# Adjacency loads in half-height transfers, spread weight loads, and a new order of the steps of the last four tiles

## The edit

An adjacency transfer now carries 16 rows of a column quarter instead of 32, and each queue alternates between its two quarters. The eight weight transfers are issued one for each of the first eight tiles instead of four for each of the first two, with a semaphore for each matrix, and their four turns on VectorE follow tiles 5, 6, 9 and 10 instead of 3 to 6. The fold of the counts comes in the second tile of a pair at c = 1, not in the first at c = 6. On VectorE the last four tiles are written out, with the edge steps put between the sums, statistics and scales of the tiles; the hooks on TensorE move with them.

```diff
--- before.py
+++ after.py
@@ -262,7 +262,7 @@
         cps = pb("cps", [P, H])
         fy = cps[:, P:2 * P]
 
-        names = """calm_done pairs_in last_pairs_in w_in bias_in f_bias_in const_pool const_dve consts_done plain_done last_zeroed
+        names = """calm_done pairs_in last_pairs_in w_in0 w_in1 bias_in f_bias_in const_pool const_dve consts_done plain_done last_zeroed
             xh_done diff_done xl_done0 xl_done1 w_turned keys_done adjv1_in adjv2_in
             cast_a cast_d mask_free maskT_done mm_done y_done fold_ready folded fold_used
             count_done var_done std_done shift_done norm_done count_out
@@ -295,9 +295,10 @@
         def times(ap, n):
             return ap.unsqueeze(1).to_broadcast([ap.shape[0], n, ap.shape[1]])
 
-        def load_quarter(queue, t, a):
-            queue.dma_start(adjf[R * a:R * (a + 1), t % AB, :, :],
-                            adj_tiles[t, :, :, AW * a:AW * (a + 1)]).then_inc(S[f"adj_in{t % AB}"], 16)
+        def load_quarter(queue, t, a, k):
+            queue.dma_start(adjf[R * a + R // 2 * k:R * a + R // 2 * (k + 1), t % AB, :, :],
+                            adj_tiles[t, R // 2 * k:R // 2 * (k + 1), :, AW * a:AW * (a + 1)])\
+                .then_inc(S[f"adj_in{t % AB}"], 16)
 
         def chunk(ap, i):
 
@@ -315,8 +316,9 @@
             if t >= AB:
                 queue.wait_ge(S["cast_a"], t - AB + 1)
                 queue.wait_ge(S["cast_d"], min(t - AB + 1, DT))
-            for a in range(2 * half, 2 * half + 2):
-                load_quarter(queue, t, a)
+            for k in range(2):
+                for a in range(2 * half, 2 * half + 2):
+                    load_quarter(queue, t, a, k)
 
         def load_x(queue, i, half=None):
             p = slice(0, P) if half is None else slice(half * P // 2, (half + 1) * P // 2)
@@ -346,12 +348,11 @@
             for t in range(3, 5):
                 load_half(sp, t, 0)
 
-            def load_weights(w):
-
-                for a in range(A):
-                    sp.dma_start(wraw[R * a:R * (a + 1), w, :].rearrange("p (j n) -> p j n", n=P),
-                                 (Wq, Wk)[w][:, P * a:P * (a + 1)].rearrange("(j r) n -> r j n", r=R))\
-                        .then_inc(S["w_in"], 16)
+            def load_weights(w, a):
+
+                sp.dma_start(wraw[R * a:R * (a + 1), w, :].rearrange("p (j n) -> p j n", n=P),
+                             (Wq, Wk)[w][:, P * a:P * (a + 1)].rearrange("(j r) n -> r j n", r=R))\
+                    .then_inc(S[f"w_in{w}"], 16)
 
             def load_biases():
                 for w, src in enumerate((bq, bk)):
@@ -362,11 +363,11 @@
             for t in range(T):
                 if t + 5 < T:
                     load_half(sp, t + 5, 0)
-                if t < 2:
-                    load_weights(t)
-                if t == T - 4:
+                if t < 2 * A:
+                    load_weights(t // A, t % A)
+                if t == 2 * A:
                     load_biases()
-                if t == T - 2:
+                if t == T - 3:
                     sp.wait_ge(S["count_done"], len(BATCH))
                     sp.dma_start(count_dram.rearrange("(p t) o -> p (t o)", p=P), count[:, :])\
                         .then_inc(S["count_out"], 16)
@@ -486,7 +487,7 @@
                     .then_inc(S["xl_done1"], 1)
 
             def cast(t, segments):
-                act_e.wait_ge(S[f"adj_in{t % AB}"], 16 * A * (t // AB + 1))
+                act_e.wait_ge(S[f"adj_in{t % AB}"], 16 * 2 * A * (t // AB + 1))
                 if t >= MB:
                     act_e.wait_ge(S["mask_free"], t - MB + 1)
                 for q in segments:
@@ -547,7 +548,7 @@
                     cast(t + 3, range(A))
                     if t + 6 < T:
                         load_half(act_e, t + 6, 1)
-                if t == T - 1:
+                if t == T - 2:
                     a.activation(warm[:, 1:2], self_col[:, :], ACT.Exp)
                     edge_exps()
                     a.activation(warm[:, 2:3], self_col[:, :], ACT.Sqrt)
@@ -760,28 +761,32 @@
                 first_low(t, C - 1)
 
             PE_HOOKS = {
-                (12, 6): [lambda: edge_slots(0, C1, "f_act1_done", "f_slot1_done")],
-                (13, 3): [first_edges],
-                (13, 6): [lambda: edge_slots(C1, EC + 1, "f_act2_done", "f_slot2_done")],
-                (14, 0): [second_edges],
-                (14, 2): [spread_edges],
-                (15, 3): [lambda: edge_heads(0), lambda: edge_heads(1)],
-                (15, 5): [lambda: edge_sums(0, 6)],
-                (15, 7): [lambda: edge_sums(6, 12)],
+                (11, 7): [lambda: edge_slots(0, C1, "f_act1_done", "f_slot1_done")],
+                (12, 2): [first_edges],
+                (13, 2): [lambda: edge_slots(C1, EC + 1, "f_act2_done", "f_slot2_done")],
+                (13, 4): [second_edges],
+                (13, 6): [spread_edges],
+                (14, 3): [lambda: fold_parts(len(BATCH) - 1)],
+                (14, 5): [lambda: edge_heads(0)],
+                (14, 6): [lambda: edge_heads(1)],
+                (14, 7): [lambda: edge_sums(0, 4)],
+                (15, 0): [lambda: edge_sums(4, 8)],
+                (15, 1): [lambda: edge_sums(8, 12)],
+                (15, 2): [lambda: edge_sums(12, 14)],
+                (15, 4): [over_heads],
+                (15, 6): [edge_rows],
+                (15, 7): [lambda: edge_sums(14, 15)],
             }
             for t in range(2, T):
                 ready(t)
                 for c in range(C):
                     for hook in PE_HOOKS.get((t, c), ()):
                         hook()
-                    if t % OG == 0 and c == 6:
+                    if t % OG == 1 and c == 1 and t < T - 1:
                         fold_parts(t // OG)
                     high(t, c)
                     ins = low(t, c)
                 ins.then_inc(S["mm_done"], 1)
-            edge_sums(12, 15)
-            over_heads()
-            edge_rows()
             edge_sums(15, T)
             row_means()
 
@@ -868,7 +873,7 @@
                 setup(v.tensor_tensor(act[:, 0:EC], pr[:, :, 0], pr[:, :, 1], ALU.not_equal))
 
             def cast(t, segments):
-                dve.wait_ge(S[f"adj_in{t % AB}"], 16 * A * (t // AB + 1))
+                dve.wait_ge(S[f"adj_in{t % AB}"], 16 * 2 * A * (t // AB + 1))
                 for q in segments:
                     ins = v.tensor_scalar(by_word(t, q), columns(t, q), 1.0, 0.0, ALU.is_equal, ALU.add,
                                           accum_out=parts[:, t, q:q + 1])
@@ -911,11 +916,13 @@
 
             tiles = Chain(dve, S["dve_tile"])
 
-            def plain_rows(t):
+            def plain_sums(t):
                 dve.wait_ge(S["mm_done"], t + 1)
                 dve.wait_ge(S["count_done"], 1 + next(n for n, (lo, hi) in enumerate(BATCH) if lo <= t < hi))
                 v.scalar_tensor_tensor(out=yy[:, t, :], in0=xs[:, t, :], scalar=kx[:, t:t + 1], in1=ps[t % PB][:, :],
                                        op0=ALU.mult, op1=ALU.add).then_inc(S["y_done"], 1)
+
+            def plain_stats(t):
                 dve.wait_ge(S["y_done"], t + 1)
                 tiles(v.bn_stats(stats[:, t, :], yy[:, t, :]))
                 tiles(v.bn_aggr(mv[:, t, :], stats[:, t, :]))
@@ -1014,6 +1021,10 @@
                                             op0=ALU.add, op1=ALU.mult))
                 v.tensor_tensor(hot[:, lo:hi, :], times(iota_f[:, 1:SL + 1], hi - lo), wide(slot[:, lo:hi], SL),
                                 ALU.is_equal).then_inc(S[done], 1)
+
+            def slots_found():
+                dve.wait_ge(S["f_compact_done"], 1)
+                v.tensor_copy(ffound[:, :], cps[0:SL, 0:3]).then_inc(S["f_found_done"], 1)
 
             def edges_found():
                 v.tensor_copy(total[:, :], eb[:, EC:EC + 1])
@@ -1063,7 +1074,7 @@
             def turn_weights(n):
 
                 w, half = n // 2, slice(2 * (n % 2), 2 * (n % 2) + 2)
-                dve.wait_ge(S["w_in"], 16 * A * (w + 1))
+                dve.wait_ge(S[f"w_in{w}"], 16 * A)
                 v.transpose(wT[:, w, half, :].rearrange("p i (j r) -> p i j r", r=R),
                             wraw[:, w, :].rearrange("p (j b i) -> p i j b", b=R, i=HT)[:, half])\
                     .then_inc(S["w_turned"], 1)
@@ -1112,11 +1123,14 @@
                 fast(v.scalar_tensor_tensor(out=fd, in0=ftot[:, 2:3], scalar=1.0, in1=fm[:, :], op0=ALU.add,
                                             op1=ALU.subtract))
 
-            def finish_rows():
-                row = fq[:, 2, :]
+            row = fq[:, 2, :]
+
+            def join_edges():
                 fast(v.tensor_scalar(fq[:, 0, :], fg[:, 0, :], fd, None, ALU.mult))
                 dve.wait_ge(S["f_edges_done"], 1)
                 fast(v.tensor_tensor(fq[:, 1, :], ea[:, 0:P], fq[:, 0, :], ALU.add))
+
+            def finish_rows():
                 dve.wait_ge(S["f_y_done"], 1)
```

(64 more changed lines are left out.)

## The program it belongs to

```python
q = (x[sub] @ Wq.T + bq).reshape(-1, 8, 64)
k = (x[obj] @ Wk.T + bk).reshape(-1, 8, 64)
att = ((q * k).sum(-1) / 8).T
scores = zeros(8, n, n); scores[:, sub, obj] = att      # sub, obj: the pairs
scores = where(adj == 0, -inf, scores)
scores[:, i, i] = 1e-07
attn = softmax(scores, axis=2)
y = (attn.sum(axis=0) / 8) @ x
out = layernorm(x + y)
```

## The kernel as it stood

| what | before |
| --- | --- |
| time, median of 3 runs | 176.76 us (175.0 to 177.09) |
| time of the profiled execution | 173.9 us, span 172.1 us |
| PE, DVE, ACT busy, share of the span | 82%, 64%, 42% |
| PE busy, 30 to 40 us | 6.42 of 10 us |
| PE busy, 55 to 73 us, DMA rate there | 15.34 of 18 us, 244 GB/s |
| PE busy, 73 to 125 us | 52.00 of 52 us |
| PE busy, 128 to 145 us, granted clock there | 11.15 of 17 us, 0.84 |
| PE busy, 153 to 172 us, granted clock there | 3.79 of 19 us, 0.59 |

### Its profile

One profiled execution on the slowest core, in us unless ns is written; L12 is line 12 of the kernel. 1 busy time (PEld: TensorE's weight loads), 2 busy tenths in 40 slices (PEclk: granted clock), 3 DMA queues, 4 the chain that ended last, 5 costly groups with the idle time before them and its releaser, 6 DMA issues.

```text
span 172.1 us, 2596 instructions
## 1 busy us (share of the span) xinstructions
PE 140.3 (82%) x850; PEld 65.2 (38%) x850; DVE 109.3 (64%) x337; ACT 72.4 (42%) x174; POOL 82.5 (48%) x89
## 2 busy tenths in 40 slices
PE   7988999685999999399999999999989609983200
PEld 2433334232444444144444444446434207552100
DVE  4397799656685950499998776579652982337500
ACT  0475586356678200677267765570220310501100
POOL 1777778777777777777777775000000330000020
PEclk9999999997899999999999999999999975996555
DMA  5999999999999999888977998031002020000100
GB/s 156 251 299 328 386 315 199 192 236 229 194 231 223 189 329 261 204 205 240 235 179 232 245 216 246 1 118 38 0 4 122 15 80 4 0 4 0 67 15 0
DMA packets 19177, 27.92 MB, mean 162 GB/s; under 512 B 4268, under 2 KB 8748, under 8 KB 19160
## 3 DMA queue, kind: packets, MB, share of 16 engines
q1 hardware_dynamic: 11304, 17.00, 39.2%
q10 hardware_dynamic: 5200, 10.49, 24.3%
q0 software_dynamic: 2656, 0.23, 1.7%
HBM read 23.45 MB, written 4.27 MB: 161 GB/s over the span
## 4 chain that ended last, share of the span: by engine, by line
PE 42%; DMA 20%; DVE 15%; ACT 10%; issue 4%; SPq 3%; POOLq 1%; ACTq 1%; DVEq 0%
PE ps L596 18%; PE ps L602 17%; DMA adjf<-in_adj_dram 12%; DMA xs<-in_x_dram 8%; ACT mask L493 5%; DVE area L1141 3%; DVE maskT L888 2%; PE cps L669 2%; ACT xh L480 2%; SPq L299 1%; DVE yy L917 1%; ACT xl L485 1%; DVE stats L920 1%; PE ea L650 1%; PE cps L631 1%
## 5 line engine op out<-in xcount | busy, mean ns | idle before, releaser
L400 POOL DMA_INDIRECT adjv<-in_adj_dram,key_i x79 | 77.8, 985 | 27.1 <-issue 23.8
L596 PE MATMUL ps<-xh,maskT 128*128 128x512 f16 x256 | 76.4, 385 | 2.5 <-DVE maskT L888 1.9
L602 PE MATMUL ps<-xl,maskT 128*128 128x512 f16 x256 | 76.0, 383 | 1.0 <-ACT xl L485 0.5
L493 ACT ACTIVATE mask<-adjf 128x512 f16<-128x512 f32 x58 | 36.7, 644 | 16.5 <-DMA adjf<-in_adj_dram 16.4
L602 PEld LDWEIGHTS ps<-xl,maskT 128*128 128x128 bf16 x256 | 25.0, 99 | 32.9 <-ACT xl L485 1.8
L596 PEld LDWEIGHTS ps<-xh,maskT 128*128 128x128 f16 x256 | 23.9, 99 | 32.2 <-DVE maskT L888 4.0
L888 DVE STREAM_TRANSPOSE maskT<-mask 128x1024 f32<-128x1024 f32 x16 | 19.9, 1242 | 17.3 <-ACT mask L493 17.0
L506 ACT ACTIVATE yb<-yy,shift,rstd 128x512 f32<-128x512 f32 x16 | 13.0, 814 | 17.1 <-DVE shift L927 17.1
L917 DVE SCALAR_TENSOR_TENSOR yy<-xs,kx,ps 128x512 f32<-128x512 f32 x16 | 11.9, 742 | 10.9 <-PE ps L602 10.2
L400 POOL DMA_INDIRECT fg<-in_x_dram,fi x2 | 2.3, 1130 | 30.0 <-DVE fsub_i L1023 29.7
L500 ACT ACTIVATE std<-mv 128x1 f32<-128x1 f32 x16 | 3.2, 202 | 31.4 <-DVE mv L922 25.8
(11 more groups left out here) (160 smaller groups left out, 89.4 us busy)
## 6 DMA issues: line engine op xcount, KB each, us to landing
adjf<-in_adj_dram ACTq DMA_DIRECT2D x32, 256.0 KB
adjf<-in_adj_dram SPq DMA_DIRECT2D x32, 256.0 KB
out_dram<-yb SPq DMA_DIRECT2D x7, 512.0 KB, 4.3
xs<-in_x_dram ACTq DMA_DIRECT2D x3, 512.0 KB, 15.4
xs<-in_x_dram SPq DMA_DIRECT2D x3, 512.0 KB, 16.2
adjv<-in_adj_dram,key_i POOLq DMA_INDIRECT x79
yy<-in_L_gnn_Wq_dram SPq DMA_DIRECT2D x4, 256.0 KB
yy<-in_L_gnn_Wk_dram SPq DMA_DIRECT2D x4, 256.0 KB
```

Source lines behind the costliest of these rows:

```text
L400: pool.indirect_dma_start(out=out_, out_offset=None, in_=table, in_offset=bass.IndirectOffsetOnAxis(ap=index, axis=0)).then_inc(S[done], 16)
L493: ins = a.activation(by_word(t, q), columns(t, q), ACT.Copy, accum_out=parts[:, t, q:q + 1])
L596: ins = mm(ps[t % PB][:, :], maskT[:, t % TB, c, :, b], xh[:, 2 * c + b, :], start=(c == 0 and b == 0), stop=False)
L602: ins = mm(ps[t % PB][:, :], maskB[:, t % TB, c, :, b], xl[:, 2 * c + b, :], start=False, stop=(c == C - 1 and b == 1))
```

## Timing with the edit

The kernel now needs 13.9% more time.

The changed kernel takes 199.22 us (median of 4 runs, 197.48 to 201.99) against 175.88 us for the kernel before: 1.139 times as long, 95% interval 1.121 to 1.158. The profiled execution took 201.99 us, the longest of the four; its span is 200.1 us, against 172.1 us before.

What follows compares the result with a forecast made beforehand. TensorE was taken to bound the middle from 73 us, 6.9 us a tile. Terms -2.7 + 1 + 1 - 3.4 made about -4 us, overlapping waits another 1.5 off: 171.3 us, range 164.5 to 176.5.

Steps and rivals of the forecast that it cites:

- the price of the small transfers: Adjacency transfers of 16 rows: only their doubled issues were charged, 1 us on; no row says they move faster than 32.
- the counter-case: Up to 70 us, small transfers and their issues slow the saturated stretch some 5%, 3.5 us: 179 us; chance of slower 0.11.
- 2.7 us off: Front, 55 to 73 us: six of eight weight transfers go behind tile 7's adjacency, removing TensorE's standstill of 2.7 us.
- my terms for those parts: Whole change without the doubled issues: 2.7 us off at the front, 1 us on for tail waits, 3.4 us off behind last matmul.
- The issue term: ScalarE at 37 to 52 us: twice as many adjacency issues, about 0.45 us each, 0.9 us a tile; 1 us on.
- The wait for the turned rows: Tail, before L650: TensorE's wait of 5.8 us would still be 4 to 5 us under the new order.
- the new wait for the flags at the hook in tile 11: TensorE at (11, 7): flags come after a weight turn of 2.07 us and a later fold; about 2.5 us of new wait.
- from the last sum to the last row: Behind the last matmul: 6.35 us become about 2.6; the scatter may wait 0.4 us for the last store; 3.4 us off.
- 1 us for its waits: Tail ahead of the last sum: the turned-row wait and new wait at (11, 7) together put 1 us on.
- The 1.5 us that I took off for overlapping waits: Whole kernel: waits that overlap give back another 1.5 us beyond the summed terms.

## Review

### Why the prediction was wrong

I forecast 171.3 us and a gain; the kernel became slower, 199.2 us. The step that failed is the price of the small transfers. I charged them only with their issue time, 1 us, and the transfer itself with nothing, on the ground that no row says that 16 rows move faster than 32. Whether they move slower I asked only in the counter-case, where I gave them 3.5 us. They cost 28 us: put alone on the kernel before, they took it from 175.6 to 203.3 us. In the changed kernel they cost 32 us, as it took 166.9 us with 32-row transfers put back.

**The main cause.** A transfer that writes 16 neighbouring partitions makes each adjacency packet slower in a stretch where the DMA engines are the limit. Put alone on the kernel before, the transfers took its DMA rate from 40 to 55 us down from 218 to 144 GB/s, with the engines as busy. It is the place of writing, shown from both sides: with the same pieces read and every second partition written, the 2 KB packets went from a median of 180 to 115 ns; with every second row read and 16 neighbours written they stayed at 180 ns, and the kernel at 201.3 us. It is not the number of transfers: as many of the same size, with 32 rows and two row blocks each, took 173.2 us. The order of the transfers is a small part: with the two halves of a quarter one behind the other the kernel took 197.5 instead of 203.3 us. The Trainium skill, page SBUF — State Buffer, section Door 1: The DMA port swizzle, says that four neighbouring partitions and those 32 further share a port and that bandwidth goes by the ports reached, 104 GB/s measured for 16 partitions and 189 for 32. The traces agree in direction, by a factor of 1.5 (144 against 218 GB/s, two queues at work); they do not show ports, and a set of 16 scattered partitions that reaches few ports was not tried, so why neighbours are slow stays open.

**How it became time.** ScalarE waited 41.0 us for adjacency instead of 16.4, TensorE 21.2 us for masks instead of 1.9, and the adjacency became 48% of the chain that ended last, where it had been 12%. Up to about 140 us every tile came late, so all that the change gained at the front was gone before it could count. TensorE also ran slower behind its waits: after the one of 9.1 us a pair of matmuls took 0.85 us instead of 0.43, from 139 to 143.5 us, and its busy time in the whole run rose from 140.3 to 147.7 us.

**The front without it.** I took 2.7 us off because fewer weights would stand ahead of tile 7's adjacency, and put 1 us on for the doubled issues. With 32-row transfers put back the changed kernel took 166.9 us, 8.7 us under the kernel before, where my terms for those parts made 5.1 us. TensorE's gap of 2.7 us between 55 and 73 us did close (18.00 of 18 us busy), and in the way that I said: tile 7's mask was turned at 61.3 us instead of 71.2. A like wait of 2.60 us at the fold at 40.7 us closed too, and that term was missing: I had seen the fold move in the diff and counted nothing for it. A wait of 1.02 us for a mask came in its place, but the matmuls behind it no longer ran at 0.85 us a pair instead of 0.43 (granted clock from 40 to 55 us 0.89 before, 1.00 then), so it was worth about 3 us. The issue term cannot be read there, as that kernel has no doubled issues. Where they are doubled with 32 rows no loss is to be seen in the time (173.2 us).

**The tail.** The waits came as I said. The wait for the turned rows is 3.7 us, where I said 4 to 5 (5.8 before); the new wait for the flags at the hook in tile 11 is 2.3 us, where I said 2.5; from the last sum to the last row it is 2.63 us, where I said 2.6 (6.35 before). The stretch ahead of the last sum I had wrong. In the profiled executions of the two kernels, 165.3 and 172.1 us, the one with 32-row transfers put back is 6.0 us ahead in tile 6, only 3.0 us ahead at the last sum and 6.8 us at the end. I charged that stretch 1 us for its waits; it lost 3.0, as TensorE was busy 77.5 us in it instead of 74.3. The edge steps that I took off behind the last sum moved ahead of it, onto TensorE: 10 of its matmuls stand behind that sum now, where 38 did. So a gain near the one forecast came of a front that I had put too low and a loss that I had put too low, and that is luck. The 1.5 us that I took off for overlapping waits had no row behind it.

### What to carry to other kernels

Before splitting a transfer, write down which partitions it writes, not only its bytes: here 128 KB over 32 partitions were as good as 256 KB, and 128 KB over 16 neighbours cost 16% of the kernel. When DMA engines are the limit, compare the time of a packet before and after; a busy share near 1 in both kernels hides that the bytes per us have fallen by a third. And time the parts of a bundled change apart: here a gain of 5% was hidden behind one line that cost three times as much.

### What the runs showed of the hardware

Slow packets are not slow alone: in the changed kernel the 512 B weight packets had a median of 62 ns and the 4 B completions 19 ns; with 32-row transfers put back in it, and the weights still spread, they had 42 and 11 ns. The 4 KB packets, of x to 64 or 128 partitions at a time and of the output, kept their median, 167 against 165 ns. Putting the 16-row halves of a quarter next to each other in the queue brought back only 4 to 6 of 28 us. An issue that writes every second partition took 621 ns on ScalarE's queue, one to neighbours 450 ns, so a kernel whose DMA was as fast as before (212 GB/s) still lost 5%, with ScalarE, which both issues and computes, at 21% of its chain for adjacency issues alone.
